# Layer statistics inside the first layer's rounds, and gathers of the second layer issued pair after pair

### What does this kernel compute?

```python
edge_index = jnp.stack([src, dst])
x = x + gcn(layernorm(x))                    # 3125 nodes, 256 features, 50000 edges, two convolutions with hidden size 128
x = x + moe0(layernorm(x))                   # routing from the mean over all nodes; 2 of 8 experts, the same two for every node
x = x + gat(layernorm(x), edge_index)        # 4 heads of 64; softmax over the edges into each node
x = x + moe1(layernorm(x))                   # 2 of 8 experts by node
...
def moe0(x):
    logits = jnp.mean(x, axis=1) @ Wr + br
    routing_weights = jax.nn.softmax(logits, axis=-1)
    ...
    top_w, top_i = jax.lax.top_k(rw_tok, K)
    h = jax.nn.gelu(jnp.einsum('nd,edf->enf', xf, W1) + b1[:, None, :], approximate=False)
    y = jnp.einsum('enf,efd->end', h, W2) + b2[:, None, :]
```

### What does the change do?

In the first layer a table SECOND says which blocks are projected in which round: v - 6 for rounds 6 to 11, blocks 6 and 7 in round 12, v - 5 up to round 16, blocks 12 and 13 in round 17, v - 4 from round 18. Three blocks (LEFT) stay behind the loop. VectorE finishes a round's blocks in the round after, takes their bn_stats at once (new tiles stats1, mv1), and their bn_aggr a round later. Behind the loop only the last blocks' statistics remain. The layer norm's apply, the transposes and the copies go by seven chunks of four blocks (CH), the two halves of the features in banks 0 and 1, each half with its own wait; ScalarE's sums are 2 x 7 in place of 2 x 5. The rows beyond TAIL are masked in rstd. On TensorE the plan's matmuls into banks 3 to 5 stand behind the logits, the plan's transposes behind the layer's; on VectorE the plan's copies stand behind the selection. The bias matmuls use bank 2.

In the second graph layer GpSimd waits before each even tile t >= 4 for the pair of tiles two in front, the five semaphores take turns by pair and no longer by batch, and ScalarE waits on all five for each batch.

```diff
+SECOND = [[] if v < 6 else [v - 6] if v < 12 else [6, 7] if v == 12 else [v - 5] if v < 17 else [12, 13] if v == 17 else [v - 4] for v in range(-(-(N + -(-E // 256)) // P))]
+LEFT = range(SECOND[-1][-1] + 1, NB)
...
+def landed(pair):
+    same = range(pair % (RING // BT), pair + 1, RING // BT)
+    return 16 * (GB + sum(min(2, ET - 2 * p) for p in same))
...
+                if t % 2 == 0 and t >= 4:
+                    pool.wait_ge(row_in[(t // 2 - 2) % (RING // BT)], landed(t // 2 - 2))
                 pool.indirect_dma_start(ring[:, t % RING, :], None, table3[:, :],
-                                        bass.IndirectOffsetOnAxis(ap=IDX[:, t:t + 1], axis=0)).then_inc(row_in[t // BT % (RING // BT)], 16)
+                                        bass.IndirectOffsetOnAxis(ap=IDX[:, t:t + 1], axis=0)).then_inc(row_in[t // 2 % (RING // BT)], 16)
...
+            act.wait_ge(var_ready, 2)
+            act.activation(rstd[:, :], mv1[:, :, 1], ACT.Sqrt, bias=eps[:, 0:1]).then_inc(std_ready, 1)
+            for c in range(len(CH)):
+                for k in range(2):
+                    act.wait_ge(tr_ready, len(CH) + 2 * c + k + 1)
+                    act.activation(XT[:, k, C0[c] * P:(C0[c] + CH[c]) * P], ps[:, k, 0:CH[c] * P], ACT.Copy,
+                                   accum_out=msum[:, k, c:c + 1]).then_inc(xt_ready, 1)
...
-                act.wait_ge(row_in[b % (RING // BT)], 16 * GB + 16 * BT * (b // (RING // BT)) + 16 * n)
+                for pair in range(-(-(b * BT + n) // 2) - RING // BT, -(-(b * BT + n) // 2)):
+                    if pair >= 0:
+                        act.wait_ge(row_in[pair % (RING // BT)], landed(pair))
...
-            BEHIND = 8
...
+                    if n and len(SECOND[v]) == 2:
+                        project(SECOND[v][0])
                     if v:
                         pick(n, v - 1)
-                    if n and v >= BEHIND:
-                        project(v - BEHIND)
+                    if n and SECOND[v]:
+                        project(SECOND[v][-1])
                 pick(n, VB - 1)
-            for b in range(VB - BEHIND, NB):
+            for b in LEFT:
                 project(b)
 
...
+            for c in range(len(CH)):
+                pe.wait_ge(ln_ready, len(CH) + c + 1)
+                for k in range(2):
+                    if c:
+                        pe.wait_ge(xt_ready, 2 * len(CH) + 2 * (c - 1) + k + 1)
+                    for b in range(CH[c]):
+                        ins = pe.transpose(ps[:, k, b * P:(b + 1) * P], XN[:, C0[c] + b, k * P:(k + 1) * P], ident[:, :])
+                    ins.then_inc(tr_ready, 1)
+
+            for c in range(EC):
+                pe.transpose(ps[:, 6, c * P:(c + 1) * P], SF[:, c, :], ident[:, :])
+            for c in range(EC):
+                pe.matmul(ps[:, 7, c * P:(c + 1) * P], LFR[:, c, :], identb[:, :], start=True, stop=True)
+
+            pe.wait_ge(mean_ready, 1)
+            pe.wait_ge(moe_in, 16 * 6)
+            for k in range(2):
+                ins = pe.matmul(ps[:, 0, 0:NE], mean[:, k:k + 1].broadcast_to([P, P]), Wr[:, k, :], start=(k == 0), stop=(k == 1))
+            ins.then_inc(logits_ps, 1)
+
             for c in range(EC):
                 pe.matmul(ps[:, 3, 0:STEPS], DF[:, c, :], S[:, c, :], start=(c == 0), stop=(c == EC - 1))
             for bank, col in ((4, tcol), (5, SLC)):
                 for c in range(EC):
-                    pe.matmul(ps[:, bank, 0:STEPS], col[:, c:c + 1].broadcast_to([P, P]), S[:, c, :], start=(c == 0), stop=(c == EC - 1))
-            for c in range(EC):
-                pe.transpose(ps[:, 6, c * P:(c + 1) * P], SF[:, c, :], ident[:, :])
-            for c in range(EC):
-                ins = pe.matmul(ps[:, 7, c * P:(c + 1) * P], LFR[:, c, :], identb[:, :], start=True, stop=True)
+                    ins = pe.matmul(ps[:, bank, 0:STEPS], col[:, c:c + 1].broadcast_to([P, P]), S[:, c, :], start=(c == 0), stop=(c == EC - 1))
             ins.then_inc(plan_ps, 1)
...
+                pe.matmul(ps[:, 2, 2 * f:2 * f + 2], b1rows[:, f * P:(f + 1) * P], sel[:, 0:2], start=True, stop=True)
+            pe.matmul(ps[:, 2, D:2 * D], sel[:, 2:3].broadcast_to([NE, P]), b2rows[:, :], start=True, stop=True).then_inc(bias_ps, 1)
...
+            ch.mark(dve.tensor_scalar(endc[:, 3:4], iotaP[:, :], float(TAIL), None, ALU.is_lt))
...
+            def stats_of(b):
+                dve.wait_ge(o_taken, b + 1)
+                ch.mark(dve.bn_stats(stats1[:, b, :], X[:, b, :]))
+
+            def spread_of(blocks):
+                for b in blocks:
+                    ch.mark(dve.bn_aggr(mv1[:, b, :], stats1[:, b, :]))
...
-                if v >= 9:
-                    if v == 9:
-                        dve.wait_ge(w_in, 64)
-                    finish2(v - 9)
-            for b in range(VB - 9, NB):
+                if v == 7:
+                    dve.wait_ge(w_in, 64)
+                if v >= 8:
+                    dve.wait_ge(dve_op, ch.value())
+                    spread_of(SECOND[v - 2])
+                if v >= 1:
+                    for b in SECOND[v - 1]:
+                        finish2(b)
+                    for b in SECOND[v - 1]:
+                        stats_of(b)
+            rest = SECOND[VB - 1] + list(LEFT)
+            for b in rest:
                 finish2(b)
-            dve.wait_ge(o_taken, NB)
+                if b > rest[0]:
+                    stats_of(b - 1)
+            stats_of(NB - 1)
+            dve.wait_ge(dve_op, ch.value())
+            spread_of(SECOND[VB - 2] + rest)
+            dve.wait_ge(dve_op, ch.value())
+            dve.nop().then_inc(var_ready, 1)
             dve.nop().then_inc(x_ready, NG)
-
-            dve.wait_ge(x_ready, NG)
+            dve.wait_ge(std_ready, 2)
+            ch.link(dve.reciprocal(rstd[:, :], rstd[:, :]))
+            ch.link(dve.tensor_tensor(rstd[:, NB - 1:NB], rstd[:, NB - 1:NB], endc[:, 3:4], ALU.mult))
+            for c in range(len(CH)):
+                for b in range(C0[c], C0[c] + CH[c]):
+                    ins = dve.tensor_scalar(XN[:, b, :], X[:, b, :], mv1[:, b, 0:1], rstd[:, b:b + 1], ALU.subtract, ALU.mult)
+                    if b < C0[c] + CH[c] - 1:
+                        ch.mark(ins)
+                ins.then_inc(ln_ready, 1)
...
+            plan_marks()
+            dve.wait_ge(xt_ready, 4 * len(CH))
...
+            dve.wait_ge(plan_ps, 2)
+            ch.mark(dve.tensor_copy(IDX[:, :], ps[:, 6, 0:STEPS]))
+            ch.mark(dve.tensor_copy(LFT[:, :], ps[:, 7, 0:STEPS]))
+            ch.mark(dve.tensor_copy(RG2[0:1, :], ps[0:1, 5, 0:STEPS]))
+            ch.link(dve.tensor_tensor(BLK[:, :], iotaK[:, :], ps[:, 4, 0:STEPS], ALU.subtract))
+            ch.link(dve.scalar_tensor_tensor(DLOC[:, :], BLK[:, :], -float(P), ps[:, 3, 0:STEPS], ALU.mult, ALU.add))
```

More of the change, by code:

```diff
@@ L798, in _ @@
         def _(act):
[L799 to L809, removed]
             act.wait_ge(pads, 5)
@@ L1039, in _ @@
         def _(pe):
[L1040 to L1047, removed]
-                            ins = pe.transpose(flat[:, c:c + P], XN[:, g * GB + b, k * P:(k + 1) * P], ident[:, :])
-                    ins.then_inc(tr_ready, 1)
             pe.sem_inc(step_ps, 4)
@@ L1202, in _ @@
                 for c in range(EC):
-                    pe.matmul(ps[:, bank, 0:STEPS], col[:, c:c + 1].broadcast_to([P, P]), S[:, c, :], start=(c == 0), stop=(c == EC - 1))
-            for c in range(EC):
-                pe.transpose(ps[:, 6, c * P:(c + 1) * P], SF[:, c, :], ident[:, :])
-            for c in range(EC):
-                ins = pe.matmul(ps[:, 7, c * P:(c + 1) * P], LFR[:, c, :], identb[:, :], start=True, stop=True)
-            ins.then_inc(plan_ps, 1)
-            pe.wait_ge(x_ready, NG)
-            transpose_group(1)
-            pe.wait_ge(mean_ready, 1)
-            pe.wait_ge(moe_in, 16 * 6)
-            for k in range(2):
-                ins = pe.matmul(ps[:, 4, 0:NE], mean[:, k:k + 1].broadcast_to([P, P]), Wr[:, k, :], start=(k == 0), stop=(k == 1))
-            ins.then_inc(logits_ps, 1)
+                    ins = pe.matmul(ps[:, bank, 0:STEPS], col[:, c:c + 1].broadcast_to([P, P]), S[:, c, :], start=(c == 0), stop=(c == EC - 1))
+            ins.then_inc(plan_ps, 1)
             pe.wait_ge(sel_out, 1)
             for f in range(FC):
-                pe.matmul(ps[:, 5, 2 * f:2 * f + 2], b1rows[:, f * P:(f + 1) * P], sel[:, 0:2], start=True, stop=True)
-            pe.matmul(ps[:, 6, 0:D], sel[:, 2:3].broadcast_to([NE, P]), b2rows[:, :], start=True, stop=True).then_inc(bias_ps, 1)
+                pe.matmul(ps[:, 2, 2 * f:2 * f + 2], b1rows[:, f * P:(f + 1) * P], sel[:, 0:2], start=True, stop=True)
+            pe.matmul(ps[:, 2, D:2 * D], sel[:, 2:3].broadcast_to([NE, P]), b2rows[:, :], start=True, stop=True).then_inc(bias_ps, 1)
             def first(u):
@@ L1472, in _ @@
             ch = Chain(dve, dve_op)
-            def layer_norm(n, std, loaded=lambda g: None, between=lambda: None):
```

(20 more changed lines are left out.)

21 lines of the change are left out of this document (7 added, 14 removed).

### What does the profiler show before the change?

The page is one execution under the profiler, slowest core; times in us unless marked ns, Lnnn a source line. Parts: engine busy times, 40 slices in busy tenths (PEclk is TensorE's granted clock), DMA queues, the critical chain, the costliest instruction groups (busy, mean ns, idle before and its releaser), DMA issues.

```text
span 1975.0 us, 26764 instructions
## 1 busy us (share of the span) xinstructions
PE 1493.0 (76%) x7684; PEld 986.4 (50%) x7685; DVE 992.5 (50%) x1959; ACT 579.3 (29%) x1251; POOL 705.4 (36%) x820
## 2 busy tenths in 40 slices
PE   2479999999998699993257667777768774799951
PEld 1334444566665466672124333344335564799851
DVE  4799999545134753433225444444447387122214
ACT  0466666200000223331023332333325232233210
POOL 5100000234243000115756666666663350422343
PEclk9789999999999799996567777777778775899975
DMA  8100000000200100002423333333331013566644
GB/s 265 49 0 0 0 0 0 1 1 6 66 9 1 62 1 12 23 18 83 107 80 91 92 90 96 92 91 94 94 90 27 22 41 111 189 214 212 203 150 125
DMA packets 93699, 143.64 MB, mean 73 GB/s; under 512 B 14412, under 2 KB 61419, under 8 KB 93460
## 3 DMA queue, kind: packets, MB, share of 16 engines
q0 software_dynamic: 26432, 70.50, 12.9%
q1 hardware_dynamic: 51308, 42.19, 6.7%
q10 hardware_dynamic: 15848, 29.56, 4.6%
HBM read 116.56 MB, written 25.64 MB: 72 GB/s over the span
## 4 chain that ended last, share of the span: by engine, by line
PE 65%; issue 10%; DVE 9%; another core or an unknown queue 6%; ACT 4%; POOL 2%; DMA 2%; ACTq 1%; SPq 0%; POOLq 0%; DVEq 0%
PE ps L1326 12%; PE ps L1180 11%; PE ps L1121 9%; PE ps L1444 5%; PE ps L1458 5%; PE ps L1232 4%; PE ps L1125 4%; PE ps L1246 3%; PE ps L1331 3%; ACT mem L955 2%; POOL mem L748 2%; PE ps L1265 1%; PE ps L1371 1%; PE ps L1148 1%
## 5 line engine op out<-in xcount | busy, mean ns | idle before, releaser
L748 POOL DMA_INDIRECT mem<-table,mem x391 | 375.2, 960 | 200.6 <-issue 104.5
L1326 PE MATMUL ps<-mem 128*128 x832 | 329.5, 494 | 6.9 <-issue 2.2
L720 POOL TENSOR_SCALAR mem<-mem 128x128 f32<-128x128 f32 x156 | 105.4, 690 | 468.3 <-ACT mem L874 304.7
L955 ACT ACTIVATE mem<-ps x416 | 162.8, 391 | 373.3 <-PE ps L1326 180.8
L1331 PE MATMUL ps<-mem 128*128 128x264 bf16 x416 | 136.1, 327 | 161.2 <-issue 86.9
L1121 PE MATMUL ps<-mem 128*128 128x400 bf16 x816 | 208.4, 337 | 28.8 <-DVE mem L1628 13.2
L1180 PE MATMUL ps<-mem 128*128 128x384 bf16 x1300 | 225.1, 329 | 4.5 <-DMA mem<-L_gnn_b_dram 3.7
L1628 DVE TENSOR_TENSOR mem<-mem 128x1600 bf16<-128x1600 f16 x204 | 200.1, 981 | 0.0
L1326 PEld LDWEIGHTS ps<-mem 128*128 128x128 f32 x832 | 159.2, 238 | 79.3 <-issue 61.7
L872 ACT ACTIVATE mem<-ps x204 | 170.8, 837 | 83.4 <-PE ps L1121 76.4
L1180 PEld LDWEIGHTS ps<-mem 128*128 128x128 bf16 x1300 | 126.7, 99 | 90.0 <-DMA mem<-L_gnn_b_dram 3.9
(11 more groups left out here) (439 smaller groups left out, 2037.9 us busy)
## 6 DMA issues: line engine op xcount, KB each, us to landing
mem<-L_ffn_W_dram ACTq DMA_DIRECT2D x56, 512.0 KB
ys<-mem SPq DMA_DIRECT2D x1, 7168.0 KB
ys<-mem SPq DMA_DIRECT2D x56, 128.0 KB
mem<-table,mem POOLq DMA_INDIRECT x395
mem<-x_dram SPq DMA_DIRECT2D x8, 640.0 KB, 8.0
mem<-L_ffn_W_dram SPq DMA_DIRECT2D x4, 1024.0 KB, 6.7
table<-mem SPq DMA_DIRECT2D x6, 528.0 KB
xn_d<-mem SPq DMA_DIRECT2D x6, 512.0 KB, 2.9
```

Of the source, the lines that this page charges most:

```text
L748: pool.indirect_dma_start(ring[:, t % RING, :], None, table3[:, :], bass.IndirectOffsetOnAxis(ap=IDX[:, t:t + 1], axis=0)).then_inc(row_in ...
L955: act.activation(Uf[:, bass.ds(to, ROW)], flat[:, bass.ds(bank, ROW)], ACT.Copy).then_inc(st_out, 1)
L1326: pe.matmul(flat[:, bass.ds(bank, ROW)], OH[:, q % 2, s, :], ringW[:, bass.ds(slot, ROW)], start=False, stop=False, skip_group_check=True) ...
```

### How long did it take before?

| | us |
|---|---|
| median of 3 runs | 1975.33 (1973.2 to 1977.73) |
| the profiled execution: own time | 1976.72 |
| its span | 1975.0 |
| its mean granted TensorE clock | 0.853 |
| first layer, rounds of n = 0 / n = 1 | 361.9 to 493.7 / 493.7 to 637.1 |
| layer norm, router, expert load | 637.1 to 685.8 |
| first experts | 685.8 to 912 |
| second graph layer: gathers and steps | 919.9 to 1496 |
| join, second experts, output | 1496 to 1975 |

### Did it help?

New time over old: 0.9942, so faster.

The changed kernel takes 1964.39 us (median of 5 runs, 1958.86 to 1966.85) against 1975.33 before (5 runs): ratio 0.9942, 95% interval 0.9921 to 0.9962. Run again later beside other kernels (e8), it took 1965.34 against 1970.38, ratio 0.9969, interval 0.9953 to 0.9985 (1961 to 1967 us were expected of this second run). The forecast was 1969.1 us, 6.2 us less than before. Measured were 10.9 us less by the medians the first time (11.5 by the ratio), 5.0 by the medians and 6.1 by the ratio the second time. It is faster by 0.3 to 0.6%, by the mechanism that was forecast for the first layer; the pair wait gives nothing that can be measured.

The account below looks back on a forecast made before the run. PE bounds the first layer's second loop, order of work the stretch behind it; neither POOL nor DMA is full. First layer -8.2 plus ACT +2 gives -6.2 us, forecast 1969.1 us; case range 1963 to 1975, 8-in-10 range 1958 to 1980.

Parts of the forecast that it names:

- the pair wait: Second layer's gathers on POOL: wait already met by 0.8 us or more, slowest landing 2.9 us; 0 us on POOL.
- The loop: First layer's second round loop: four more projects inside and PE's waits for finishes; +9.8 us, bounds 6 to 13.
- The end of the statistics: First layer, loop end to last bn_aggr: only the last blocks' work remains, 7.2 us instead of 18.0; gain 10.8.
- From there to the mean: First layer, last bn_aggr to mean: chunks paced by DVE, 11.8 us instead of 19.0; gain 7.2.
- the 14.8 us: First layer, last bn_aggr to mean: the stage's length by the skill's clock rule, 3 us more; part of rival 2.
- The plan's new place: First layer, mean to first expert matmul: plan's matmuls and copies moved here, 13.5 us instead of 11.7; loss 1.8.
- the first four expert matmuls: Start of the expert FFN: PE arrives warm, 1.76 us instead of 3.65 cold; gain 1.8.
- Sum of the first layer: First layer's terms together, +9.8 - 10.8 - 7.2 + 1.8 - 1.8: -8.2 us, bounds -14 and +2.
- the 2 us of ACT: Second layer: four more semaphore waits per batch on ACT over 25 batches; +2 us, bounds 0 and +6.
- The slower case: Rival 3, second layer: landings over 3.76 us make the pair wait bind POOL; 1980 to 1987 us, chance 0.16.
- the clock eats the gain: Rival 2, first layer: cold transposes, cold plan or another cold round eat the gain; 1972 to 1979 us, chance 0.18.
- the pacing frees PE: Rival 1, second layer: fewer gathers under way return a quarter of ACT's remote waits, 25 us; 1944 us, chance 0.08.

Follow-up runs that it names:

- e1: The change's first-layer part alone, second layer as in the kernel before: 1962.05 us against 1973.59, ratio 0.9933.
- e5: The whole change, but GpSimd waits before every gather for the single gather two in front: 2019.11 us against 1970.38 before, ratio 1.0249.
- e4: The whole change, but the plan is called behind the round's finishes and statistics instead of ahead of them: 1951.95 us against 1973.59 before, ratio 0.989.
- e6: The change with the plan behind the finishes and the transposes taking turns over four banks instead of two: 1953.08 us against 1970.38 before, ratio 0.9915.
- e2: The kernel before with only the pair wait and its five semaphores added, first layer as before: 1971.01 us against 1973.59, ratio 0.9989.
- e9: As e6, but every fourth gather waits for the gather two in front, the others for the one five in front: 1962.15 us, ratio 0.9941 to before.
- e7: As e6, with the second layer's gathers and waits as before the change: 1954.49 us against 1970.38 before, ratio 0.9932.
- e3: The whole change, but projects stay in their old rounds, seven left behind the loop; statistics still in the rounds: 1959.58 us against 1973.59 before, ratio 0.9919.
- e11: As e9, but every sixteenth gather waits for the gather two in front: 1952.02 us against 1974.35 before, ratio 0.9881.
- e10: As e9, but every eighth gather waits for the gather two in front: 1957.59 us against 1974.35 before, ratio 0.9912.
- e12: As e9, but every sixth gather waits for the gather two in front: 1955.71 us against 1971.47 before, ratio 0.9909.

### Why was the prediction right, point by point?

**The loop.** Forecast +9.8 us; the loop ended at 646.73 against 637.13, +9.6. It had begun 0.75 us earlier, so that its own length grew by 10.35. The stalls are those named. In PE's timeline project(7) waits 1.46 us (forecast 1.5), project(8) 0.37 (0.4), the one in round 16 0.72 (0.8), project(14) behind plan_flags 2.28 (2.4) and project(17) 5.94 (5.9). Two slow rounds follow, 5.68 and 5.37 us, where the forecast has only one more than before. The one behind project(14) is a matter of chance: it came again in e8, but in e1 and e5, with the same first layer and the same wait, those 25 matmuls took 4.12 us. e4, which takes the cause away, gets the 9.6 back and more.

**The end of the statistics.** Forecast 7.2 us, measured 6.6: a gain of 11.4 in place of 10.8.

**From there to the mean.** Forecast 11.8, measured 13.7, a gain of 5.3 in place of 7.2. This term was mis-sized. The forecast compared three engines' times per chunk (1.31, 1.04, 1.28) and took the largest; but a bank is filled and emptied in turn, so that 0.64 of transposes, 0.70 of copies and 0.14 between them add up to 1.49 per chunk. That is 1.3 of the 1.9 us, by e4 and e6. The other 0.6, by which the change is behind e4, goes with the clock, as PE's timeline and windows show:

```profile
655.77 3.40 PE L1201 MATMUL ps<-mem 128*128 128x128 f32 x16 [0.17 <-DVE mem L1744]
659.46 1.15 PE L1201 MATMUL ps<-mem 128*128 128x128 f32 x8 [0.28 <-ACT mem L887]
```

```profile
655.77:659.17 3.40, 3.38 (x16) 2.61 (x16) 3.40 (x11) 1.92 (x6) 0.00 (x0) 0.64 0.22 58
659.46:666.30 6.84, 5.25 (x36) 3.82 (x37) 3.83 (x17) 5.78 (x21) 0.00 (x0) 1.00 0.00 0
```

16 took 3.40 us at a mean granted clock of 0.64, then 8 took 1.15. The clock had fallen before these 16 began (0.79 from 653.65 to 655.60, 0.50 at their start), and it came back within them. It then stayed at 1.00, though PE waited 0.19 to 0.35 us between the pieces. The section "HAM oscillation — how this bites in real kernels" of the Trainium skill, "TensorE: Matmul & The Clock Gate", tells of a kernel whose waits are longer than the pieces of work in front of them and whose every piece starts at the lower clock; the waits here are a third of the pieces, but for the last two transposes, and the 14.8 us that the prediction drew from it did not come. With four banks (e6) the stage is the forecast's 11.8.

**The plan's new place.** Forecast 13.5 from the mean to the first expert matmul, measured 12.2 (before 11.7): PE went through all 24 passes at full clock, 2.90 + 5.61 us. But, against the forecast, the first four expert matmuls took 3.37 us at a granted clock of 0.58, hardly less than the 3.65 of before (in e4 they took 1.97). A loss of 0.5 and a gain of 0.3 stand where 1.8 and 1.8 were forecast; the two errors cancel.

**Sum of the first layer.** Forecast -8.2; at the first expert matmul it is 9.6 - 11.4 - 5.3 + 0.5 = -6.6, 6.9 at the next (684.74 against 691.59). This pair of executions is one of several. From the start of the second loop to the first expert matmul it took 192.1 us before and 195.5 in e2, whose first layer is the old one; with the change's first layer it took 186.3, and 184.4, 184.6 and 186.1 in e1, e5 and e8. So the gain lies between 5.8 and 11.1 us by these executions; the spread goes with the rounds and transposes that ran at the lower clock. That the total came so near is in part luck: the stage to the mean gave 1.9 us less than forecast, and the 2 us of ACT were not spent.

**The pair wait.** Forecast 0 us on GpSimd and +2 on ACT. POOL's line over the stage reads like the earlier trace rows, and one of the few gaps put down to a landing is this:

```profile
931.41 0.95 POOL L759 DMA_INDIRECT mem<-table,mem  x1 [0.60 <-DMA mem<-table,mem]
```

In the timeline of the whole stage there are 5 such gaps among the 391 gathers, 2.46 us together, 0.96 above the usual 0.30. So the wait was met nearly always, as forecast, but by less than the forecast's 0.8 us. In e5 a gather starts as soon as the one two in front is seen to have landed:

```profile
916.64 0.94 POOL L758 DMA_INDIRECT mem<-table,mem  x1 [0.60 <-DMA mem<-table,mem]
...
919.62 0.94 POOL L758 DMA_INDIRECT mem<-table,mem  x1 [0.56 <-DMA mem<-table,mem]
```

916.64 to 919.62 is 2.98 us from a start to the start that waits for it, 0.78 below the 3.76 that the pair wait leaves. But there only two gathers are under way. In e9 such a wait stands behind a run of gathers, as in the change:

```profile
947.37 0.95 POOL L760 DMA_INDIRECT mem<-table,mem  x1 [0.30 <-issue]
948.62 0.95 POOL L760 DMA_INDIRECT mem<-table,mem  x1 [0.30 <-issue]
950.89 0.95 POOL L760 DMA_INDIRECT mem<-table,mem  x1 [1.32 <-DMA mem<-table,mem]
```

From 947.37 to 950.89 it is 3.52 us; over the 39 gathers of e9 whose release the profile puts down to a landing, the median is 3.55 and the shortest 3.48. So the pair wait was met by some 0.2 us, and the prediction's 2.9 for the slowest landing was too short. ACT's +2 is not seen. From the first gather to the end of the last step it was 632.5 us before, 630.9 in e1 and 631.6 in e7, all without the pair wait; with it 633.5 after, 628.2 in e2, 630.8 in e3, 633.0 in e4, 627.7 in e6 and 632.7 in e8. The two groups overlap, and e7 without the waits is not faster than e6.

**What the profiled runs add to it.** Between the two profiled executions the spans differ by 10.0 us, 3 more than the first layer. This lies in the second experts, which the change does not touch: from their first matmul to the last it took 262.7 us before and 259.0 after, and between 257.8 and 261.1 in the other twelve runs. PE's tile matmuls from 1640 to 1960, before, after, and in e2:

```profile
L1444 PE MATMUL ps<-mem 128*128 128x128 f32 x896 | 116.4, 286 | 44.5 <-issue 38.7 <-DVE mem L2106 5.9
```

```profile
L1448 PE MATMUL ps<-mem 128*128 128x128 f32 x896 | 117.5, 288 | 33.7 <-DVE mem L2117 23.1 <-issue 10.6
```

```profile
L1453 PE MATMUL ps<-mem 128*128 128x128 f32 x896 | 118.8, 290 | 30.7 <-issue 15.8 <-DVE mem L2115 14.9
```

The idle time of 44.5 us was that of one execution; e2, with the first layer of before, has 30.7. So some 7 of the 10.0 us between these two executions are the change's. That the 10.9 us of the first measurement hold a like share of chance is likely but not shown; the second measurement, 6.1 by its ratio, fits it, and e1's 13 us do not.

**The rivals.** The slower case, a wait that binds, is real when the distance is shorter (e5), and did not occur. That the clock eats the gain occurred in part: two slow rounds and 16 slow transposes, all inside the sum. That the pacing frees PE did not occur with this wait: e2 and e7 leave no room for the 25 us that the rival names. For a wait that breaks the stream it holds (e5, e9), only that GpSimd then becomes the bound.

### What carries over to other kernels?

When work is pulled into a loop, read on each engine what stands in front of the instruction that the next one waits for. Here the same denser table made the loop 10.4 us longer with the plan ahead of the finish and 0.1 to 2.0 with it behind (e4, e6). Where two engines hand a bank back and forth, add up their times: here 0.64, 0.70 and 0.14 us made 1.49 per chunk, and four banks brought the stage down to what the slowest engine needs. And a wait on something that has landed costs nothing and does nothing, as the pair wait here; whether a stream should be throttled is learned only from a wait that binds.

### What was not expected?

PE's late semaphores in the second layer vanish when the gathers come in runs of four with a break, and are back with runs of six (idle time inside the steps 7.8 and 97.5 us), although the mean spacing of e9, 1.53 us, is close to that of the change, 1.47 (573.6 us for 391). They begin with PE's first steps, before the ring is full. The lowest ratios are those of e11 (0.9881) and e4 (0.989); their intervals overlap those of e6, e10 and e12.
